# Late w1 in eight pieces, unread products in TensorE's waits, and four output buffers with eight row lists

### What does this kernel compute?

```python
# x: 6250 x 256 float32, 100000 edges; D = 256, H = 512, E = 8 experts, 2 per row
deg  = zeros(n).at[dst].add(1.0)                    # how often each node is a target
f    = four centralities of deg and noise, each times a 64-vector, plus a bias
x    = x + (relu(f @ W1g + b1g) @ W2g + b2g)        # GNN stage
xn   = layernorm(x) * gamma + beta
i, w = top 2 of (xn @ Wr + br), softmax over the two
y    = sum over the two chosen e of  w_e * (gelu(xn @ W1[e] + b1[e]) @ W2[e] + b2[e])
out  = x + y
```

### What does the change do?

`w1` is loaded one expert at a time, two of the eight pieces after the stores of each of groups 1 to 4. TensorE gets products that nobody reads (128x128 by 128x128 bf16, into bank 7): 150 before the GNN stage, 30 and then 10 in every slot behind the last tile, 50 before the last place sum, 12 and 60 around the second slot's transposes. `ybuf` gets four buffers, placed behind the output biases in the same arena, and `y_row` eight lists; VectorE no longer waits for sent adds before it fills `y_row`, and waits for slot s-4 instead of s-2 before it fills `ybuf`. GpSimd's own waits before an add stay. The first loop of slots is written out on GpSimd and on VectorE.

```diff
-        y_row = sb("y_row", [P, 4, 2], U32)
+        y_row = sb("y_row", [P, 8, 2], U32)
...
-        ybuf = view(4 * RW, 4 * D).rearrange("p (b h d) -> p b h d", b=2, h=2)
+        at_y = at_b2 + E * D
+        ybuf = view(at_y, 8 * D).rearrange("p (b h d) -> p b h d", b=4, h=2)
...
             sp.wait_ge(S["degree"], 1)
-            for k in range(KD):
-                sp.dma_start(w1r[:, :].rearrange("p (e k h) -> p e k h", e=E, k=KD)[:, :, k, :],
-                             w1[:, k * P:(k + 1) * P, :].rearrange("e p h -> p e h")).then_inc(S["w1_in"], 16)
+            def load_w1(first, end):
+                for e in range(first, end):
+                    sp.dma_start(w1r[:, e * EW:(e + 1) * EW].rearrange("p (k h) -> p k h", k=KD),
+                                 w1[e].rearrange("(k p) h -> p k h", p=P)).then_inc(S["w1_in"], 16)
...
+                if 1 <= g <= E // 2:
+                    load_w1(2 * g - 2, 2 * g)
...
-            with pool.Fori(3, EARLY // 4) as i:
-                for q in range(4):
-                    send_y(4 * i + q, q, 4 * i + q + 1, 2 * i + q // 2)
+            for s in range(12, EARLY):
+                send_y(s, s % 4, s % 8, s + 1, s // 2)
...
-            def softmax(s, q, pair):
-                if later(s, 4):
-                    dve.wait_ge(y_sent[q % 2], 32 * (pair - 1))
-                dve.tensor_copy(y_row[:, q, :], xg[:, q % 2, :, D])
+            def softmax(s, q, row):
+                dve.tensor_copy(y_row[:, row, :], xg[:, q % 2, :, D])
...
-                if later(s, 2):
-                    dve.wait_ge(y_sent[q % 2], 32 * pair)
+                if later(s, 4):
+                    dve.wait_ge(y_sent[q % 2], 32 * (pair - 1))
...
-            with dve.Fori(0, (EARLY - 4) // 8) as i:
+            for i in range((EARLY - 4) // 8):
...
+            def keep_warm(count):
+                for n in range(count):
+                    pe.matmul(bank[7][:, 0:P], three[:, :], three[:, :], start=True, stop=True)
+
             pe.wait_ge(S["bias_moved"], 48)
+            keep_warm(150)
...
+                if slot == TILES + 1:
+                    pe.wait_ge(S["x1_ready"], TILES)
+                if slot > TILES:
+                    keep_warm(30 if slot == TILES + 1 else 10)
+                if slot == LAST_SLOT:
+                    keep_warm(50)
...
             turn_x(0, 0, 16)
+            keep_warm(12)
             turn_x(1, 1, 16)
+            keep_warm(60)
```

More of the change, by code:

```diff
@@ L248, in gnn_ffn_kernel @@
         at_cmp = at_gt
-        assert at_b2 + E * D <= 4 * RW and RINGS == 5 and 4 * D <= RW
-        ybuf = view(4 * RW, 4 * D).rearrange("p (b h d) -> p b h d", b=2, h=2)
+        assert at_b2 + E * D <= 4 * RW and RINGS == 5
+        at_y = at_b2 + E * D
+        assert at_y + 8 * D <= 5 * RW
+        ybuf = view(at_y, 8 * D).rearrange("p (b h d) -> p b h d", b=4, h=2)
         xn = view(2 * RW, 2 * KD * TILE).rearrange("p (b k n) -> p b k n", b=2, k=KD)
@@ L523, in carry_waits, with send_y @@
                 pool.tensor_tensor(fence[:], fence[:], fence[:], ALU.add).then_inc(S["carried"], 1)
-            def send_y(s, q, n, pair, rows=TILE):
+            def send_y(s, q, row, n, pair, rows=TILE):
                 pool.wait_ge(S["y_ready"], 2 * s + 2)
@@ L538, in send_y @@
                 for h in range(rows // P):
-                    pool.indirect_dma_start(out=out[:, :], out_offset=bass.IndirectOffsetOnAxis(y_row[:, q, h:h + 1], 0),
-                                            in_=ybuf[:, q % 2, h, :], in_offset=None,
+                    pool.indirect_dma_start(out=out[:, :], out_offset=bass.IndirectOffsetOnAxis(y_row[:, row, h:h + 1], 0),
+                                            in_=ybuf[:, q, h, :], in_offset=None,
                                             compute_op=ALU.add).then_inc(y_sent[q % 2], 16 * TILE // rows)
@@ L547, in _ @@
             for s in range(12):
-                send_y(s, s % 4, s + 1, s // 2)
+                send_y(s, s % 4, s % 8, s + 1, s // 2)
                 g, j = divmod(BETWEEN + s, GROUP)
@@ L551, in _ @@
                     scatter(GROUPS - 2 + g, j, j + 1)
-            with pool.Fori(3, EARLY // 4) as i:
-                for q in range(4):
-                    send_y(4 * i + q, q, 4 * i + q + 1, 2 * i + q // 2)
+            for s in range(12, EARLY):
+                send_y(s, s % 4, s % 8, s + 1, s // 2)
             with pool.Fori(0, SMALL) as i:
                 for q in range(8):
-                    send_y(8 * i + EARLY + q, q % 4, 8 * i + EARLY + q + 1, 4 * i + EARLY // 2 + q // 2, rows_at(q, True))
+                    send_y(8 * i + EARLY + q, q % 4, (EARLY + q) % 8, 8 * i + EARLY + q + 1, 4 * i + EARLY // 2 + q // 2, rows_at(q, True))
             for q in range(4):
-                send_y(SLOT_TILES - 4 + q, q, SLOT_TILES - 3 + q, (SLOT_TILES - 4 + q) // 2)
+                send_y(SLOT_TILES - 4 + q, q, (SLOT_TILES - 4 + q) % 8, SLOT_TILES - 3 + q, (SLOT_TILES - 4 + q) // 2)
         @block.scalar
@@ L656, in scale_y @@
                 for h in range(n // P):
-                    act.activation(ybuf[:, q % 2, h, :], ybuf[:, q % 2, h, :], ACT.Copy,
+                    act.activation(ybuf[:, q, h, :], ybuf[:, q, h, :], ACT.Copy,
                                    scale=weight[:, q, h:h + 1]).then_inc(S["y_ready"], TILE // n)
@@ L678, in _ @@
             act.wait_ge(S["early_table"], 1)
-            act.wait_ge(S["w1_in"], 16 * KD)
+            act.wait_ge(S["w1_in"], 16 * E)
             for s in range(2):
@@ L1040, in bias_y @@
                 dve.wait_ge(S["weight_ready"], s + 1)
-                if later(s, 2):
-                    dve.wait_ge(y_sent[q % 2], 32 * pair)
+                if later(s, 4):
+                    dve.wait_ge(y_sent[q % 2], 32 * (pair - 1))
                 b, h = q % 2, n // P
-                dve.tensor_tensor(ybuf[:, b, 0:h, :], bank[6 + b][:, 0:h * D].rearrange("p (h d) -> p h d", h=h),
+                dve.tensor_tensor(ybuf[:, q, 0:h, :], bank[6 + b][:, 0:h * D].rearrange("p (h d) -> p h d", h=h),
                                   b2_bc[:, bass.ds(e * D, D)].unsqueeze(1).to_broadcast([P, h, D]),
@@ L1048, in expert_step @@
             def expert_step(s, q, next_in, experts, pairs, last=False, late=False):
-                b = q % 2
+                b, row = q % 2, (s + 1 if isinstance(s, int) else q + 5) % 8
                 if later(s, 2):
@@ L1065, in expert_step @@
                 if not last:
-                    softmax(s + 1, (q + 1) % 4, pairs + (q + 1) // 2)
-            dve.wait_ge(S["w1_in"], 16 * KD)
+                    softmax(s + 1, (q + 1) % 4, row)
+            dve.wait_ge(S["w1_in"], 16 * E)
             dve.wait_ge(S["b1_in"], 16 * KH)
@@ L1078, in _ @@
             low_weights(1, 1, e)
-            softmax(1, 1, 0)
+            softmax(1, 1, 1)
             split_x(1, 1)
```

### Where does the old version spend its time?

One profiled execution on the slowest core, in us unless ns is written; L12 is line 12 of the kernel. 1 busy time (PEld: TensorE's weight loads), 2 busy tenths in 40 slices (PEclk: granted clock), 3 DMA queues, 4 the chain that ended last, 5 costly groups with the idle time before them and its releaser, 6 DMA issues.

```text
span 609.2 us, 15394 instructions
## 1 busy us (share of the span) xinstructions
PE 511.7 (84%) x4361; PEld 478.0 (78%) x4362; DVE 468.3 (77%) x1205; ACT 395.1 (65%) x912; POOL 309.1 (51%) x304
## 2 busy tenths in 40 slices
PE   1779718799997676999988999899999999989990
PEld 1569715677776676999888999898999999989990
DVE  5999986177778679788877878787888888878850
ACT  4998402455556463777666786677787878767850
POOL 5000100017777774788887555544645645563564
PEclk9999859699998578999999999899999999999996
DMA  3920059225874572576655553444454544444533
GB/s 64 288 84 3 1 167 375 95 83 176 245 226 164 142 242 68 135 161 130 114 105 84 86 89 62 71 86 72 70 94 69 84 81 86 69 72 80 84 44 44
DMA packets 58090, 68.44 MB, mean 112 GB/s; under 512 B 12867, under 2 KB 44813, under 8 KB 57918
## 3 DMA queue, kind: packets, MB, share of 16 engines
q0 software_dynamic: 20736, 27.13, 25.2%
q1 hardware_dynamic: 37310, 40.78, 23.7%
HBM read 31.52 MB, written 36.34 MB: 111 GB/s over the span
## 4 chain that ended last, share of the span: by engine, by line
PE 31%; DVE 25%; DMA 16%; issue 15%; POOL 5%; ACT 3%; DVEq 2%; POOLq 1%; ACTq 1%; SPq 0%
DMA out_dram<-arena,y_row 12%; DVE arena L727 5%; PE bank L1243 5%; PE bank L1244 4%; PE bank L1245 4%; PE bank L1175 4%; POOL out_dram L539 3%; DMA out_dram<-arena 2%; PE bank L1260 2%; PE bank L1261 2%; PE bank L1259 2%; PE bank L1193 2%; DVE arena L731 2%; DVE xtl L1014 2%; PE bank L1230 2%
## 5 line engine op out<-in xcount | busy, mean ns | idle before, releaser
L539 POOL DMA_INDIRECT out_dram<-arena,y_row x108 | 180.9, 1675 | 36.1 <-issue 35.5
L644 ACT ACTIVATE hbuf<-bank,b1cur 128x256 f32<-128x256 f32 (+1 forms) x224 | 97.8, 463 | 93.6 <-PE bank L1245 93.6
L1243 PE MATMUL bank<-xth,w1cur 128*128 128x256 f32 (+1 forms) x448 | 132.7, 296 | 27.8 <-DVE xtl L1014 27.5
L512 POOL DMA_INDIRECT routed<-arena,dest x98 | 101.0, 1030 | 87.2 <-DVE dest L865 57.6
L1244 PE MATMUL bank<-xtl,w1cur 128*128 128x256 f32 (+1 forms) x448 | 129.6, 289 | 0.0
L1245 PE MATMUL bank<-xth,w1cur 128*128 128x256 f32 (+1 forms) x448 | 129.5, 289 | 0.0
L1259 PE MATMUL bank<-w2h,hth 128*128 x432 | 125.9, 292 | 0.6 <-DVE htl L1025 0.6
L1260 PE MATMUL bank<-w2l,hth 128*128 x432 | 121.4, 281 | 0.0
L1261 PE MATMUL bank<-w2h,htl 128*128 x432 | 121.4, 281 | 0.0
L1243 PEld LDWEIGHTS bank<-xth,w1cur 128*128 128x128 f32 x448 | 88.8, 198 | 33.4 <-issue 21.9
L1244 PEld LDWEIGHTS bank<-xtl,w1cur 128*128 128x128 f32 x448 | 89.2, 199 | 0.0
(11 more groups left out here) (210 smaller groups left out, 891.6 us busy)
## 6 DMA issues: line engine op xcount, KB each, us to landing
xg<-routed SPq DMA_DIRECT2D x52, 259.0 KB, 2.8
arena<-in_x_dram SPq DMA_DIRECT2D x6, 896.0 KB, 7.4
w2l<-in_L_ffn_W_dram SPq DMA_DIRECT2D x1, 4096.0 KB, 18.7
w1r<-in_L_ffn_W_dram SPq DMA_DIRECT2D x2, 2048.0 KB, 16.0
out_dram<-arena SPq DMA_DIRECT2D x7, 512.0 KB, 6.8
routed<-pad_rows SPq DMA_DIRECT2D x9, 259.0 KB, 3.9
out_dram<-arena SPq DMA_DIRECT2D x6, 384.0 KB, 2.6
out_dram<-arena,y_row POOLq DMA_INDIRECT x108, 4.1
```

What stands on the lines that cost most here:

```text
L512: pool.indirect_dma_start(out=routed[:, :], out_offset=bass.IndirectOffsetOnAxis(dest[0:rows, g % RINGS, k, j:j + 1], 0), in_=ring[g % RIN ...
L539: pool.indirect_dma_start(out=out[:, :], out_offset=bass.IndirectOffsetOnAxis(y_row[:, q, h:h + 1], 0), in_=ybuf[:, q % 2, h, :], in_offse ...
L644: act.activation(hbuf[:, b, m, 0:n], bank[2 + 2 * b + m // 2][:, (m % 2) * TILE:(m % 2) * TILE + n], ACT.Gelu, bias=b1cur[:, b, m:m + 1]). ...
L1243: pe.matmul(o, w1cur[:, b, 0, cols], xth[:, b, k, 0:n], start=(k == 0), stop=False)
```

### How long did it take before?

| what | value |
|---|---|
| median of three runs | 608.89 us |
| the profiled execution, its own time | 610.87 us |
| its span in the trace | 609.2 us |
| its mean granted TensorE clock | 0.932 of full speed |
| busy: TensorE, VectorE, ScalarE, GpSimd | 511.7, 468.3, 395.1, 309.1 us |
| indirect DMAs that add into `out` (L539) | 108, 180.9 us of GpSimd, 4.1 us to landing |
| loads of `w1` | 2 of 2048 KB, 16.0 us to landing |

### What was expected?

The prediction took a chain of waits to bound the kernel: the first store, the handover, the slots with their end. Its terms sum as 7 + 3 + 13 + 3 = 26 us, 609 - 26 = 583 us, between 572 and 595 us.

### Faster or slower?

Run time went down by 4.8%.

| | before | after |
|---|---|---|
| median (4 runs each) | 608.80 us | 579.82 us (577.6 to 580.83) |
| ratio, 95% interval | | 0.9522, 0.9484 to 0.9560 |
| span of the profiled execution | 609.2 us | 577.7 us |
| its mean granted TensorE clock | 0.932 | 0.974 |
| TensorE busy | 511.7 us (84%) | 518.0 us (90%) |

A forecast was written before the change was run, and what follows sets the result against it.

The forecast's parts named there:

- The slots: In the expert slots, eight lists and four buffers take VectorE's wait away: 13 of TensorE's 18.7 us waiting for xtl.
- The second causes most of the first: In the slots, VectorE's 19.4 us wait for sent adds before y_row causes most of TensorE's 18.7 us wait for xtl.
- GpSimd keeps its own waits and has room for it: In the slots, GpSimd still waits 70.2 us on landing adds, but 24.7 us for ScalarE, so the deeper buffer lets it lag.
- The end: At the kernel's end, the last output no longer waits for the add landing 3.75 us after issue: 3 us.
- The late w1: At the first store of new rows, 13.55 us beside w1: without w1 it lands before tile 0 is due, 7 us.
- The unread products: Near the handover to the experts and in the first slots, they raise the clock from 0.50: 3 us net.
- The price of these products: Around the transposes near the handover, 72 unread products cost some 4 to 9 us, most of it in a wait.
- The way to a slower kernel: Clock stays at 0.50 despite unread products, GpSimd's serial adds hold the slots: about 615 us; slower given 0.03.
- the terms ahead of the slots: Before the slots: 7 us at the first store of new rows and 3 us near the handover to the experts.

### Why was the prediction right, and where its terms were off?

The forecast was 583 us, 26 us less than before, as a sum of four terms; measured were 579.8 us, 29 us less. **The main cause is that VectorE hardly waits any more for GpSimd's adds into `out` (25.7 us before, 2.1 us after, from 250 us on): four output buffers together with eight row lists let the adds lag by up to two slots more, and TensorE, which waited behind VectorE, now runs almost without a break. With this part of the change alone the kernel took 586.5 us, 22.3 us less than before.**

- *The slots, forecast at 13 of the 18.7 us that TensorE waited: right in mechanism, too small.* Measured: 21.3 us, from VectorE's fourth xtl (the low parts of the fourth slot's rows, which TensorE's first layer needs) to the end of TensorE's last product. That stretch as one window, before and then after:

```profile
241.00:593.18 352.18, 332.48 (x2720) 327.48 (x2720) 280.15 (x634) 257.78 (x576) 213.59 (x179) 0.98 0.50 88
```

```profile
232.44:563.36 330.92, 325.88 (x2720) 323.58 (x2720) 277.51 (x634) 257.38 (x576) 224.20 (x179) 0.99 0.53 93
```

  TensorE's idle time fell from 19.7 to 5.0 us, which is 14.7 us. The other 6.6 us are busy time that the same products no longer take, and the forecast left this out. About half of it is clock. In the middle of the slots two of TensorE's waits took the mean granted clock down before (the clock is the third number from the end; TensorE's busy time is the first behind the length of 4.00), while afterwards every window of 4 us from 240 to 564 us has 1.00:

```profile
388.00:392.00 4.00, 2.12 (x19) 1.92 (x17) 3.72 (x8) 3.95 (x9) 3.33 (x2) 1.00 0.53 99
392.00:396.00 4.00, 3.48 (x17) 3.49 (x18) 2.60 (x9) 0.58 (x2) 1.37 (x2) 0.59 0.29 33
...
544.00:548.00 4.00, 2.56 (x15) 2.57 (x16) 3.04 (x8) 1.32 (x3) 3.12 (x4) 0.79 0.56 60
548.00:552.00 4.00, 4.00 (x29) 4.00 (x29) 2.74 (x6) 3.14 (x9) 1.12 (x1) 0.79 0.72 128
```

  The missing shares, 0.41, 0.21 and 0.21 of 4 us, make 3.3 us, an estimate. Where the other 3 us of busy time went stays open.
- *"The second causes most of the first": VectorE's wait before the row list (19.4 us) holds TensorE. True, but it was one of two gates on the same adds.* In the step of slot s, VectorE waits for the add of s-4 before it fills one of two buffers, and at the end of that step for the add of s-3 before it fills one of four lists. The next step's wait for a buffer is for this same add of s-3, so it finds it done. The trace before therefore puts 19.4 us on the lists and 6.3 us on the buffers, and these 6.3 us are two waits at the very end, where no list is filled any more. With two buffers and eight lists the wait for a buffer took 38.4 us (from 236 us on) and the kernel 599.3 us; with four buffers and four lists the wait for a list took 22.8 us and the kernel 600.4 us. The forecast took the effect of both parts together and the change had both; a price for one of them by its own row would have been wrong by far.
- *GpSimd keeps its own waits and has room for it: right.* It waited 70.2 us for landing adds before (from 250 us on) and 57.0 us after, and its wait for ScalarE's results fell from 24.7 to 8.3 us, that is, it now mostly works behind the others instead of waiting for them. The Trainium skill, DMA: Bandwidth & Descriptors, Rules for kernel authors, says that an accumulating DMA beside another access of the same bytes can lose a write and has to wait for the earlier one's semaphore, so these waits can't simply be dropped. No run here drops them.
- *The end, forecast at 3 us: right in mechanism, too large.* Measured: 1.7 us less from TensorE's last product to the end (16.0 to 14.3 us). In the kernel before, VectorE stood 4.8 us waiting for an add before the last sum of output and bias, which began 3.5 us behind the last product; now it begins 0.15 us behind it. But GpSimd then still has four adds to issue, one every 1.9 us, and these now set the end.
- *The late w1, forecast at 7 us: 6.5 us, but this term and the next don't add up.* With w1 put back to its old place the kernel took 586.35 us, 6.5 us more, and the first store of new rows took 15.78 us. With w1 late but without the unread products it took 583.5 us, and with neither 586.5 us. So the late w1 is worth 6.5 us with the products and 3.0 us without them, the products are worth 3.7 us with the late w1 and 0.1 us without it, and both together 6.6 us, where the forecast has 7 + 3 = 10 us. The mechanism was right: TensorE, which stood still from 106 to 110 us, now works through that stretch:

```profile
106.00:110.00 4.00, 4.00 (x31) 3.53 (x30) 1.10 (x3) 2.18 (x6) 0.00 (x0) 1.00 0.01 2
```

  That 6.5 us lie so near to 7 us is partly luck. The first scatter came 12.0 us earlier than before (133.8 to 121.8 us, 2.7 us of it by the unread products), more than was forecast, and about 4 us of that were lost again near 170 us, where the load of x for the seventh group has to wait for the scatters out of the row buffer that it reuses. The forecast had not looked there.
- *The unread products, forecast at 3 us near the handover to the experts: measured 3.7 us, but elsewhere.* This is the step that missed. Without them the kernel took 583.5 us. They do lift the clock near the handover, from 0.50 to 1.00, but the time from the last routing mask to the first slot's xtl is 6.24 us with them and 6.45 us without: TensorE stands in waits there, for VectorE and for loads, and its speed sets almost nothing. By the traces, what pays are the 150 ahead of the GNN stage. Without them TensorE did nothing from about 73 to 88 us, started the stage at 0.50 and had the first rows ready 2.7 us later; the 150 fill that wait from 77.3 to 87.3 us, just ahead of the features at 88.0 us.
- *The price of these products: right enough.* The 72 around the transposes took 0.83 and 3.51 us, inside the 4 to 9 us that were forecast, and most of it in a wait; the 60 outlast it, for xtl was ready at 209.5 us and the first expert product started at 210.1 us. From 12 to 60 in a row the time grows by 2.68 us, 55.8 ns for each, at a granted clock of 1.00. The Trainium skill, TensorE: Matmul & The Clock Gate, "Wait — 56ns, not 53.3ns?", gives 55.6 ns from start to start for 128 columns at full clock and 106.7 ns at half; the trace agrees with the former.
- *The way to a slower kernel, a clock that stays at 0.50, did not come:* every 4 us window from 82 to 114 us and from 186 to 230 us shows 1.00.

The forecast total of 26 us came near the measured 29 us because two errors offset each other, and that is luck. The slots and the end were forecast at 16 us and gave 22.3 us when they were changed alone (22.9 us in the traces); the terms ahead of the slots were forecast at 10 us and gave 6.6 us (8.6 us in the traces, where the kernel before ran 2 us above its median).

### What carries over to other kernels?

Where an engine waits for the same late event at two places in a row, the trace charges the wait to whichever comes first; enlarge both buffers together, since here opening one gate only moves the wait to the other (599 and 600 us against 580 us). Before unread products are added to lift a clock, look at what TensorE's next stretch sets: here they paid where its output started a store that everything waited for (2.7 us), and gave almost nothing where it stood in waits on other engines (0.2 us) or where that store was held up by the load of w1. A transfer moved away from one critical store can meet another one; follow the ring or buffer that gates the next loads when a stage starts earlier.

### What did the runs show of the hardware that was not expected?

The granted clock can stay at 0.50 while TensorE counts as busy throughout: in the kernel before it was busy for all 4.00 us of the window from 200 to 204 us, mostly with 128-column float32 transposes and 8-column products, and the clock did not rise. With 10 unread 128-column products in each slot between, it was 1.00 in every window there.

A full clock also did not help the first store of new rows when w1 was loaded beside it: with the unread products the store started 1.9 us earlier and landed 0.8 us later (15.78 against 13.07 us).
